# Key squares moved up in the attention items of six local-attention layers, and the last item's scores moved ahead of the output product

### What does this kernel compute?

```python
def attn_layer(x, Wqkv, qs, ksc, Wo):          # 16 heads of 64
    q, k, v = split_heads(x @ Wqkv)
    q, k = l2norm(q) * qs, l2norm(k) * ksc
    q = q * cos * scale + rotate_half(q) * sin * scale
    k = k * cos / scale + rotate_half(k) * sin / scale
    out = local_attention(q, k, v)             # windows of 64: own and past window, softmax
    return merge_heads(out) @ Wo
def ffn_layer(x, g, bln, W1, b1, W2, b2):
    a, gate = split(layernorm(x, g, bln) @ W1 + b1)
    return a * gelu(gate) @ W2 + b2
for i in range(6):
    x = attn_layer(shift_tokens(x), ...) + x
    x = ffn_layer(shift_tokens(x), ...) + x
```

### Which lines change?

In the items with a following one, ScalarE squares the following item's keys straight after the first half's exponential, and takes the seeds of the query norms and the copy of the past keys later. VectorE lowers the second half's scores ahead of the split of `xT`. For the layer's last item, the addition that completes the rotated keys goes from GpSimd to VectorE; its two halves of scores go ahead of the output product of the item before, and the normalisation, the turned tile of the feed-forward, its scaling and the first two hidden chunks are put in other places of the queues.

```diff
--- before.py
+++ after.py
@@ -1333,7 +1333,7 @@
 
             def run_layer(layer, final):
                 layer_tiles = (layer * TILES + 1)
-                def rotate_tile(t, before, adds_first_keys=True):
+                def rotate_tile(t, before, vector_adds=None):
                     this = (before + 1)
                     norms_before = (before * NORM_OPS)
                     norms = (this * NORM_OPS)
@@ -1344,13 +1344,15 @@
                         scale_by_norms(0, seq, this, norms)
                         pool.wait_ge(seeded[1][seq], this)
                         refine_norms(1, seq, norms_before)
-                        if seq or adds_first_keys:
+                        if seq != vector_adds:
                             add_rotated(1, seq, this)
                         scale_by_norms(1, seq, this, norms)
 
-                rotate_tile(0, layer_tiles, adds_first_keys=False)
-                for t in range(1, TILES):
+
+                rotate_tile(0, layer_tiles, vector_adds=0)
+                for t in range(1, TILES - 1):
                     rotate_tile(t, layer_tiles + t)
+                rotate_tile(TILES - 1, layer_tiles + TILES - 1, vector_adds=SEQS - 1)
 
                 def inverse_stds(before, this):
                     for seq in range(SEQS):
@@ -1435,7 +1437,7 @@
                 dve.tensor_tensor(rot[i][:], product, cos.to_broadcast([P, HEADS, HD]), ALU.mult)\
                     .then_inc(cos_done[i][item.seq], 1)
 
-            def add_first_keys(item):
+            def add_keys(item):
 
                 dve.wait_ge(cos_done[1][item.seq], item.this)
                 dve.tensor_tensor(rot[1][:], rot[1][:], sin_part[1][:], ALU.add).then_inc(rotated[1][item.seq], 1)
@@ -1547,28 +1549,31 @@
 
                 def start(first, second):
                     times_cos(1, first, None, pairs[2])
-                    add_first_keys(first)
+                    add_keys(first)
 
                 def step(previous, item, following, second):
                     last = item.before if item.seq == 0 else item.this
                     if not following:
                         statistics(layer_tiles, layer_tiles + 1)
-                        normalise(layer_tiles, layer_tiles + 1)
                     if following:
                         times_sin(0, following, item)
                         times_cos(0, following, item)
                     lower_scores(item, 0, last)
+                    if not following:
+                        normalise(layer_tiles, layer_tiles + 1)
                     if following:
                         sum_squares(0, following)
+                    lower_scores(item, 1, last)
+                    if not following:
+                        split_xnT(layer_tiles + 1, first_xnT)
                     if second:
                         split_xT(second)
-                    if not following:
-                        split_xnT(layer_tiles + 1, first_xnT)
-                    lower_scores(item, 1, last)
                     if following:
                         times_sin(1, following, item)
                         sum_squares(1, following)
                         times_cos(1, following, item)
+                    if following and not second:
+                        add_keys(following)
                     if not following:
                         second_tile = (layer_tiles + 1)
                         statistics(second_tile, (layer_tiles + 2))
@@ -1786,20 +1791,23 @@
 
                         act.wait_ge(ffn_w_loaded, (layer + 1) * DMA)
                         act.activation(w1_hi_cols[:, :], fw[:, 0:W1_COLS], ACT.Copy).then_inc(w1_hi_done, 1)
-                        scaled_xnT(first_xn_bank, layer_tiles, layer_tiles + 1, first_xnT)
-                        leading_xnT(layer_tiles, layer_tiles + 1, first_xnT)
                     if following:
                         copy_values(0, following)
                     if second:
                         copy_xT(second)
                     exponentials(item, 0)
                     if following:
-                        keep_past(item)
+                        square(1, following, item)
+                    copy_probsT(item, 0, last)
                     if following:
                         seed_norms(0, following)
-                        square(1, following, item)
-                    copy_probsT(item, 0, last)
+                    if not following:
+                        scaled_xnT(first_xn_bank, layer_tiles, layer_tiles + 1, first_xnT)
                     exponentials(item, 1)
+                    if not following:
+                        leading_xnT(layer_tiles, layer_tiles + 1, first_xnT)
+                    if following:
+                        keep_past(item)
                     copy_probsT(item, 1, last)
                     if not following:
                         keep_past(item)
@@ -2081,28 +2089,28 @@
                     pieces = [(layer * 3 + n) for n in range(1, 4)]
                     pe.wait_ge(qT_copied[seq], this)
                     turn_k(item)
+                    pe.wait_ge(kT_copied[seq], this)
                     pe.wait_ge(oT_split[previous.seq], previous.this)
+                    for half in range(2):
+                        scores(item, half, whole=True)
                     pe.wait_ge(attn_added[seq], item.before)
                     pe.wait_ge(wo_lo_done, layer + 1)
                     output(previous, 0, 2)
-                    pe.wait_ge(kT_copied[seq], this)
-                    scores(item, 0, whole=True)
-                    turn_xn(first_xn_bank, tile)
-                    scores(item, 1, whole=True)
                     pe.wait_ge(probs_ready[0][seq], this)
                     turn(1, probs[:, 0].rearrange("p i n -> p (i n)"), probsT_ready[0][seq])
-                    pe.wait_ge(xnT_split, tile)
-                    pe.wait_ge(w1_lo_done, pieces[0])
-                    hidden_chunk(0, chunks_before)
+                    turn_xn(first_xn_bank, tile)
+                    output(previous, 1, 2)
                     pe.wait_ge(v_mixed[seq], item.before * DMA)
                     pe.wait_ge(probsT_copied[0][seq], this)
                     values(item, 0).then_inc(o_ready[0][seq], 1)
                     pe.wait_ge(probs_ready[1][seq], this)
                     turn(2, probs[:, 1].rearrange("p i n -> p (i n)"), probsT_ready[1][seq])
-                    hidden_chunk(1, chunks_before)
+                    pe.wait_ge(xnT_split, tile)
+                    pe.wait_ge(w1_lo_done, pieces[0])
+                    hidden_chunk(0, chunks_before)
                     pe.wait_ge(probsT_copied[1][seq], this)
                     values(item, 1).then_inc(o_ready[1][seq], 1)
-                    output(previous, 1, 2)
+                    hidden_chunk(1, chunks_before)
                     pe.wait_ge(o_normed[seq], this)
                     turn(1, values_sum.rearrange("p h d -> p (h d)"), oT_ready[seq])
                     pe.wait_ge(w1_lo_done, pieces[1])
```

### What did one profiled run look like?

How to read it: one execution, slowest core, us unless ns; L and a number is a source line. 1 busy time by engine, 2 the same in 40 slices (tenths; PEclk the granted TensorE clock), 3 DMA queues, 4 the chain that set the end, 5 groups by cost and what they waited for, 6 DMA issues and landing times.

```text
span 3169.7 us, 76747 instructions
## 1 busy us (share of the span) xinstructions
PE 2992.1 (94%) x31034; PEld 2616.3 (83%) x31034; DVE 2204.6 (70%) x3496; ACT 1726.9 (54%) x2719; POOL 1309.4 (41%) x1665
## 2 busy tenths in 40 slices
PE   7867969999999999999999999999999999999999
PEld 6646858888988888988888988879888889888889
DVE  6685757776577776677775677775677765777765
ACT  4565545555555555555555555555555555555554
POOL 1022344544344544254443344453345443445440
PEclk9998989999999999999999999999999999999999
DMA  3100010001110002110002200012100011100011
GB/s 136 41 1 6 17 52 21 20 19 53 56 49 20 19 22 61 46 50 20 19 20 75 61 21 20 19 41 61 55 21 19 20 53 55 49 20 19 22 35 51
DMA packets 84410, 115.80 MB, mean 37 GB/s; under 512 B 12876, under 2 KB 70746, under 8 KB 80730
## 3 DMA queue, kind: packets, MB, share of 16 engines
q1 hardware_dynamic: 71130, 67.98, 7.1%
q10 hardware_dynamic: 12928, 42.91, 5.3%
HBM read 55.93 MB, written 4.19 MB: 19 GB/s over the span
## 4 chain that ended last, share of the span: by engine, by line
PE 56%; DVE 16%; issue 6%; ACT 4%; POOL 3%; SPq 1%; DMA 1%; DVEq 0%; ACTq 0%; POOLq 0%
PE pair L1905 11%; DVE top L1461 7%; PE pair L2010 4%; PE pair L2012 4%; PE pair L2011 4%; DVE probs L1464 3%; DVE sums L1450 3%; PE pair L1962 3%; ACT probs L1719 3%; PE pair L1889 3%; PE pair L1891 3%; PE pair L1890 3%; PE pair L1946 3%; PE small L1911 3%; PE small L1913 3%
## 5 line engine op out<-in xcount | busy, mean ns | idle before, releaser
L1308 POOL TENSOR_TENSOR rot<-rot,sin_part 128x1024 f32<-128x1024 f32 x186 | 443.3, 2383 | 445.1 <-DVE rot L1435 445.1
L1719 ACT ACTIVATE probs<-probs 128x1024 f32<-128x1024 f32 x192 | 203.3, 1059 | 320.2 <-DVE probs L1464 320.2
L1315 POOL TENSOR_TENSOR rot<-rot,inverse 128x1024 f32<-128x1024 f32 x192 | 365.9, 1906 | 21.3 <-POOL rot L1308 0.4
L2010 PE MATMUL pair<-x_hi,w_hi 128*114 128x256 f32 (+1 forms) x1152 | 330.4, 287 | 4.7 <-DVE x_lo L1584 4.7
L2012 PE MATMUL pair<-x_hi,w_lo 128*114 128x256 f32 (+1 forms) x1152 | 324.9, 282 | 0.0
L2011 PE MATMUL pair<-x_lo,w_hi 128*114 128x256 f32 (+1 forms) x1152 | 323.9, 281 | 0.0
L1889 PE MATMUL pair<-wqkv_hi,x_hi 128*128 128x512 f32 x720 | 300.2, 417 | 2.4 <-DVE x_lo L1491 2.4
L1891 PE MATMUL pair<-wqkv_hi,x_lo 128*128 128x512 f32 x720 | 283.5, 394 | 0.0
L1890 PE MATMUL pair<-wqkv_lo,x_hi 128*128 128x512 f32 x720 | 281.6, 391 | 0.0
L1670 ACT ACTIVATE work<-pair 128x1024 f32<-128x1024 f32 x186 | 189.3, 1018 | 166.2 <-PE pair L1891 165.9
L1461 DVE TENSOR_REDUCE top<-pair 128x8 f32<-128x1024 f32 x192 | 234.1, 1219 | 54.6 <-PE pair L1947 54.6
(11 more groups left out here) (264 smaller groups left out, 9079.6 us busy)
## 6 DMA issues: line engine op xcount, KB each, us to landing
V<-V ACTq DMA_DIRECT2D x96, 260.0 KB, 2.9
probs<-in_attn_w SPq DMA_DIRECT2D x30, 512.0 KB, 3.5
fw<-in_ffn_w ACTq DMA_DIRECT2D x6, 2140.0 KB, 9.2
xs<-stream SPq DMA_DIRECT2D x192, 64.0 KB
xs<-stream SPq DMA_DIRECT2D x192, 63.5 KB
attn_rest<-in_attn_w SPq DMA_DIRECT2D x6, 1152.0 KB, 5.3
layer_tables<-in_rope SPq DMA_DIRECT2D x6, 1024.0 KB, 5.8
bit_raw<-in_bit_w SPq DMA_DIRECT2D x3, 1024.0 KB, 6.9
```

Source lines behind the costliest of these rows:

```text
L1308: pool.tensor_tensor(rot[i][:], rot[i][:], sin_part[i][:], ALU.add).then_inc(rotated[i][seq], 1)
L1315: pool.tensor_tensor(rot[i][:], rot[i][:], inv.to_broadcast([P, HEADS, HD]), ALU.mult)\
L2010: mm(out, w1_hi[:, c, at:at + n], x_hi[:, c, :, :], start=(c == 0), stop=False)
```

### What were the times without the change?

| what | value |
|---|---|
| median of 3 runs | 3172.2 us (3171.68 to 3172.33) |
| profiled execution, time and span | 3171.47 us, 3169.7 us |
| PE busy | 2992.1 us, 94% |
| DVE busy | 2204.6 us, 70% |
| ACT busy | 1726.9 us, 54% |
| POOL busy | 1309.4 us, 41% |
| chain that ended last | PE 56%, DVE 16%, issue 6%, ACT 4%, POOL 3% |

### What was expected?

TensorE was taken to bound the layers, with small idle gaps where an item's softmax comes late. Gains of 21 us and 12 us sum to 33 us, 31 kept, giving 3141 us, range 3127 to 3157 us.

### Faster or slower?

New time over old: 1.0025, so close to no change.

The changed kernel takes 3179.67 us (median of 13 runs, 3177.53 to 3181.38) against 3171.81 us before (13 runs, 3169.91 to 3173.53): the ratio is 1.0025, with a 95% interval of 1.0017 to 1.0034. It is slower, where 31 us less were forecast. The profiled execution took 3178.13 us, with a span of 3176.3 us.

A forecast was written before the change was run, and what follows sets the result against it.

The forecast's parts named there:

- The ordinary items: In 84 ordinary items, TensorE's 0.25 us wait for the turned probabilities' eviction goes, 21 us in all.
- that shift: In an ordinary item, the second exponential comes about 0.3 us earlier, as the split on VectorE moves behind the second lowering.
- The last item: In each layer's last item, sooner rotated keys and earlier scores gain 2 us for each of six layers, 12 us.
- The overlap: In the last item, scores start earlier and the softmax overlaps the output product; part of the 12 us.
- The strongest way to the other side: Delayed seeds cost the second exponential 0.45 us, late query norms stall TensorE, in 84 items: 3205 us; slower had chance 0.03.
- the 2 us that were forecast: Gain counted per layer at the last item, with ScalarE's weight copy and the scaling remaining as waits.

### Why was the prediction wrong?

**The main cause.** In the last item of each layer the change made GpSimd's subtractions of the feed-forward weights run at the same time as VectorE's normalisation of the first two feed-forward tiles. Beside them a normalisation takes up to 2.38 us instead of 0.41 us, and what TensorE needs next stands behind it in VectorE's queue. With GpSimd made to wait until the normalisations are done, and nothing else changed, the kernel took 3154.8 us instead of 3179.7: this overlap costs 24.9 of the 36.0 us that the last item's part of the change lost. A second cause is the place of the second tile's preparation in VectorE's queue, ahead of the division of the values, while its rows are still landing: moved behind the last item, it gave 11.0 us by itself and 9.7 us with GpSimd waiting. Both edits together gave 34.6 us, 3145.1 us.

**How the change made the overlap.** Two of its moves meet. The first tile's normalisation went behind the lowering of the first half's scores. And with the sooner keys ScalarE's copy of the first weights, which starts GpSimd's subtraction, came sooner against VectorE's queue: 0.8 us behind the start of VectorE's split of the output of the item before (1667.77 and 1666.98 us in the layer shown), where it was 2.8 us (1674.09 and 1671.32 us). The gain in the ordinary items moves the whole last item and makes no overlap: with it alone no normalisation took over 0.416 us. The subtraction therefore started at 1670.45 us and the normalisation at 1672.45, inside it; before, the normalisations began at 1674.13 and 1675.08 us and the subtraction at 1676.63. ScalarE's second weight copy also came sooner (1683.93 instead of 1687.50 us), so that GpSimd's second subtraction started as soon as it had delivered the last inverse deviation (the factor that scales the normalised rows), on top of the normalisation that used it.

The Trainium skill, in "SBUF — State Buffer", section "Who interferes with whom", says that VectorE and GpSimd share a pair of SBUF ports, that a `tensor_scalar` can run in a mode that takes this pair, and that whichever is issued first holds it and the other blocks fully. The trace agrees: with the subtraction running, the normalisation of 0.41 us lasts about as long as one subtraction of 2.1 us (6.34 us for three), and with the subtraction moved it is 0.41 us again. No run shows the ports themselves.

**The ordinary items: right in mechanism, under-sized.** 21 us were forecast for 84 items, from the wait of 0.25 us for the turned probabilities. The ordinary items' part alone, put on the kernel before, took 3143.7 us, 27.9 us less, or 0.33 us an item. The term was priced by the wrong number. The list's 84 waits hold five of 1.1 us that stayed (5.6 us in all); the others are 0.20 us each. What an item gained is what the second exponential moved, 0.33 us: the second turn of probabilities starts right at its end, 0.05 us behind, so that the distance between the two turns fell from 3.89 to 3.56 us. The forecast had estimated that shift rightly, at about 0.3 us, but did not count by it.

**The last item: the step that failed.** 12 us of gain were forecast for six layers, from the 1.84 us that TensorE waited for rotated keys and from scores that start earlier, with the softmax overlapping the output product. The keys did come sooner, and the waits for them fell from 16.3 to 5.7 us in total. The overlap is the step that failed: the forecast took VectorE's and GpSimd's work in that item at the durations it had before, and as filling in time that nobody waits for. The kernel before already had one operation with the trouble in its trace: there the split of the normalised tile, at 1678.89 us, took 2.50 us beside GpSimd's subtraction. Its mean over the six layers and that of the same split of other tiles, in the kernel before (columns: busy time, mean ns of one, idle time before):

```profile
L1584 DVE TENSOR_TENSOR x_lo<-work,x_hi 128x512 fp32r<-128x512 f32 x6 | 14.8, 2466 | 2.2 <-ACT x_hi L1835 2.2
L1584 DVE TENSOR_TENSOR x_lo<-probs,x_hi 128x512 fp32r<-128x512 f32 x42 | 29.1, 693 | 57.4 <-ACT x_hi L1835 57.4
```

The change took this split away from the subtraction (at most 0.69 us in all six layers after) and put the normalisations there. The forecast did not ask which operation would stand beside the subtraction in the new order. The item's part cost 36.0 us instead of gaining 12.

**The clock.** Nothing was forecast for it. Behind TensorE's idle of 3.98 us the granted clock was 0.51 in a stretch of 3 us where it was 1.00 before, and the turn with the two hidden chunks took 5.3 instead of 3.8 us. Behind the earlier wait for the stretched first normalisation it was 0.81 over 9 us. This is a part of what the two causes cost, since it goes when they go: the mean granted clock was 0.983 in the changed kernel, 0.989 with both causes taken away, and 0.988 before. It is no small part: TensorE was busy for 3001.5 us in the changed kernel and 2987.4 us, with the same matmuls, when both causes were gone. So 14.1 of the 32.5 us between these two profiled executions (3176.3 and 3143.8 us) are matmuls that took longer, and the rest is idle time.

**The strongest way to the other side** that the forecast named, query seeds that come late and cost the second exponential, did not happen: with just that reordering the kernel was 27.9 us faster. (Its own terms, 0.45 us in 84 items, give 3210 us and not 3205.) The kernel did end on the other side, in another way.

**What stays open.** With both causes away the kernel took 3145.1 us, 1.4 us more than with the ordinary items' part alone; the runs of the two overlap. So the last item's new order, freed of its two costs, gained nothing in all. A layer of both traces, cut at the weight copy and the table loads, shows where it went: the copy came 1.5 us sooner (322.00 us behind the table load instead of 323.55), which is most of the 2 us that were forecast, but the rest of the last item took 0.8 us longer (19.13 instead of 18.34) and the feed-forward tiles 0.9 us (109.80 instead of 108.91). In the feed-forward tiles TensorE waits up to 1.8 us for the last residual addition, which the cure itself delays, since the second tile's preparation now stands ahead of it. In the last item it still waits 1.5 us a layer for the split of the item before, ahead of the scores. GpSimd's subtractions, at their new times, also stand beside two splits on VectorE, which take up to 1.44 and 1.61 us instead of 0.69. None of these was taken away by itself.

### What carries over to other kernels?

Before an operation is moved on VectorE, look at what GpSimd will be doing at its new time, not at its old one: the duration in the trace holds only for the neighbours that it had there. An in-order queue passes a stretched or late operation on to everything behind it, so that curing one wait can only move it; work for the next stage, whose rows are still in flight, belongs behind what the busiest engine is about to ask for (here it gave 9.7 to 11.0 us, and brought a smaller wait behind it). When a change has two independent parts, put each alone on the kernel before: here one was worth 27.9 us and the other cost 36.0, and the sum looked like a small loss.

### What did the runs show of the hardware that was not expected?

A normalisation of 128x256 float32 in SBUF on VectorE took 0.41 us alone and up to 2.4 us beside a subtraction on GpSimd with both inputs in SBUF, over 96 instances of each kernel; with the subtraction moved, none of the 96 took over 0.416 us. A small maximum of 128x16 with both inputs in SBUF is stretched too: the later seeds put it beside GpSimd's scaling in the ordinary items, and its mean rose from 0.175 us before to 0.401 us after, without a cost that the waits show: ScalarE waited for it 12.1 us in six items, before and after alike.

```profile
L1453 DVE TENSOR_TENSOR sums<-sums,smallest 128x16 f32<-128x16 f32 x192 | 33.6, 175 | 6.7
```

and after:

```profile
L1455 DVE TENSOR_TENSOR sums<-sums,smallest 128x16 f32<-128x16 f32 x192 | 77.0, 401 | 6.7
```

In these two rows the columns are busy time, mean ns of one, and idle time before.
